# Two cross-attentions and a dense layer on one core: interleaved statistics, one chain of scalars per period, attention weights turned first, an unrolled program

## The chip, the cores and the metric

The kernel runs on one core of a Trainium2 chip. The metric is device microseconds of one execution, and the figure of a kernel is the median of its runs. Period, pair, chain and such words are explained below. The engines are TensorE (PE), VectorE (DVE), ScalarE (ACT), GpSimd (POOL) and SyncE (SP), which here only issues DMAs.

## The reference

For each of 64 batches there is a text x (128 x 256), an audio context c and a video side f (128 x 128 each). All is float32.

```
ln(z, g, b) = (z - mean(z)) * rsqrt(var(z) + 1e-5) * g + b      # over the last axis
cma(x, z) : q = ln(x) @ Wq + bq;  k = ln(z) @ Wk + bk;  v = ln(z) @ Wv + bv
            softmax(q k^T / 16) v @ Wo + bo
y   = cma_a(x, c) + cma_v(x, f) + x
out = ln(y) @ fc_W + fc_b + y
```

So every batch needs four normalisations (x, c, f, y), each over 128 rows, two softmaxes and one dense layer.

## The kernel before

Work goes in pairs of batches, 32 of them, and every engine has its own program of periods. In period t TensorE, for instance, transposes xn and cn of pair t+1, makes the scores of pair t, the weighted context, and y of pair t-1, and the dense layer of pair t-3, and transposes yn of pair t-2 at the end. The first and last periods are written out; those between run in a hardware loop of four periods a round (`run_periods`, L202). The order in each period is written by hand, and every engine works strictly in that order; semaphores that count pairs tie the engines together.

Weights are folded once at the start (`m`, `o`, `f2`), each split into a high part in the float32r format and the low rest. In the steady part the same is done to activations: ScalarE copies a bank to a high part (xT_hi, acT_hi, yT_hi), VectorE subtracts for the low part (xT_lo L691, acT_lo L581, yT_lo L576).

A normalisation goes through three engines:
- VectorE: `bn_stats` on each batch's row block (L704 for x, L709 for c and f, L625 for y), then `bn_aggr` to mean and variance (L718, L595): six aggregates for x, c and f of pair t+3 and two for y of pair t-2.
- GpSimd: `norm_scalars` (L302), a chain of four small dependent steps: add eps (L306), power -1/2 (L308), mean times rstd (L310), one less that (L312). It runs once per period on the six columns of pair t+2 (two batches each of x, c and f) and once on the two columns of y, pair t-2. Each step waits for the one before by a semaphore. Then GpSimd applies scale and offset to c and f (L342, four steps, cn), and last, after waiting for inv_sum of pair t, multiplies the exponentials by it (L349, attn).
- ScalarE: scale and offset for x (L422, xn) and y (L449, yn).

In the early periods nothing is different on GpSimd: the order is input chain, y chain (from period 2), cn, attn. ScalarE copies the turned xn first and then the turned attn (L411, attnT). TensorE turns xn (L867), then attn of the pair before (L790), then cn (L878), then scores (L854).

x stays in `x_all` for all pairs; raw c and f, cn and y have rings of four. SP, per period, stores the result of pair t-4 (L272) once VectorE has added it (L602), then loads pair t+5, which waits until cn of the pair four back was read from the ring.

Names below: L616 adds y = bank_y + x; L571 takes the maxima of the scores; L435 on ScalarE the exponentials with their sums; L587 inverts the sums.

## Time and profile before

| | us |
|---|---|
| median of 3 runs | 275.44 (275.28 to 275.99) |
| profiled execution | 275.55 |
| its span | 273.8 |

| engine | busy us | share of the span |
|---|---|---|
| TensorE | 266.1 | 97% |
| VectorE | 229.8 | 84% |
| ScalarE | 215.3 | 79% |
| GpSimd | 190.4 | 70% |

The profiled execution has its own time; the span is the part from its first to its last recorded instruction, and 1.75 us lie around it. Busy time counts only instructions that compute; waiting for a semaphore and issuing DMAs are left out. Instructions of an engine overlap a little at their joints, so the distance between two starts is a shorter and better measure of what one occupies than its duration.

### The profile page before, as it was taken

Reading aid. Unit: us, or ns where it says so; the run is one execution under the profiler, and the core shown is the slowest. Engines: PE = TensorE matmul, PEld = TensorE weight load, DVE = VectorE, ACT = ScalarE, POOL = GpSimd, SP = SyncE. Lnnn points to the kernel's source line nnn. Section 1 sums busy time; section 2 is a strip of 40 time slices with the busy share of each in tenths; the row PEclk is TensorE's granted clock in tenths of the full one; section 3 lists DMA queues with packets and bytes.
Section 4 is the critical chain, followed back from the end, with each engine's and each line's share of the span. In section 5 each row is a group of like instructions: output and inputs, shape, how many; then the busy total and the mean of one; then the engine's idle time right before and its main releaser. Section 6 shows DMA issues by size and latency. Waiting matters only on the chain.

```text
span 273.8 us, 7661 instructions
## 1 busy us (share of the span) xinstructions
PE 266.1 (97%) x2254; PEld 260.8 (95%) x2254; DVE 229.8 (84%) x766; ACT 215.3 (79%) x596; POOL 190.4 (70%) x424
## 2 busy tenths in 40 slices
PE   7799999999999999999999999999999999999995
PEld 7687899999999999999999999999999999999985
DVE  3776889888898889888988898888989898866784
ACT  2667898889888888889888888898888888896841
POOL 1589598777778777777787777777787777772330
PEclk9999999999999999999999999999999999999999
DMA  6963220344343232333332223433332221111104
GB/s 184 324 202 102 78 80 20 97 116 120 115 115 97 61 110 78 115 115 115 115 107 87 75 89 102 115 115 115 113 105 84 83 76 38 41 41 40 40 2 153
DMA packets 36882, 27.22 MB, mean 99 GB/s; under 512 B 2305, under 2 KB 36865, under 8 KB 36866
## 3 DMA queue, kind: packets, MB, share of 16 engines
q1 hardware_dynamic: 36866, 27.03, 33.0%
q8 instruction: 7, 0.11, 0.2%
q14 instruction: 9, 0.07, 0.1%
HBM read 18.63 MB, written 8.39 MB: 99 GB/s over the span
## 4 chain that ended last, share of the span: by engine, by line
PE 85%; POOL 4%; issue 3%; DVE 2%; ACT 2%; DMA 2%; SPq 1%; DVEq 0%; POOLq 0%; ACTq 0%
PE bank_s L854 10%; PE bank_ac L893 9%; PE bank_y L928 5%; PE bank_u L913 5%; PE bank_u L908 5%; PE bank_y L924 5%; PE bank_f L829 5%; PE bank_y L923 5%; PE bank_f L841 5%; PE bank_u L909 5%; PE bank_f L828 5%; PE bank_cT L878 5%; PE bank_pT L790 5%; PE bank_xT L867 5%; PE bank_ac L811 5%
## 5 line engine op out<-in xcount | busy, mean ns | idle before, releaser
L349 POOL TENSOR_TENSOR attn<-exps,inv_sum 128x512 f32<-128x512 f32 x31 | 32.2, 1040 | 38.7 <-DVE inv_sum L587 38.6
L342 POOL TENSOR_SCALAR cn<-raw,in_rstd,in_offset 128x128 f32<-128x128 f32 x128 | 56.2, 452 | 0.4
L435 ACT ACTIVATE exps<-bank_s,neg_max 128x128 f32<-128x128 f32 x128 | 45.1, 372 | 1.1 <-DVE neg_max L571 1.1
L308 POOL TENSOR_TENSOR in_rstd<-in_var_eps,minus_half 128x6 f32<-128x6 f32 x32 | 42.3, 1322 | 2.5
L401 ACT ACTIVATE yT_hi<-bank_ac 128x512 fp32r<-128x512 f32 x28 | 16.7, 598 | 32.9 <-PE bank_ac L811 32.9
L422 ACT ACTIVATE xn<-x_all,in_offset,in_rstd 128x256 f32 (+1 forms) x64 | 35.4, 614 | 2.9 <-POOL in_offset L312 2.9
L449 ACT ACTIVATE yn<-y,y_offset,y_rstd 128x256 f32<-128x256 f32 x63 | 35.1, 623 | 1.9 <-POOL y_offset L312 1.9
L908 PE MATMUL bank_u<-xT_hi,m_hi 128*128 128x256 f32 x128 | 35.8, 302 | 0.0
L854 PE MATMUL bank_s<-cT,uT 128*128 128x128 f32 x256 | 33.9, 276 | 0.0
L893 PE MATMUL bank_ac<-attnT,cn 128*128 128x128 f32 x256 | 33.9, 276 | 0.0
L923 PE MATMUL bank_y<-o_hi,acT_hi 128*128 128x256 f32 x126 | 32.7, 282 | 0.2 <-ACT acT_hi L429 0.2
L909 PE MATMUL bank_u<-xT_hi,m_lo 128*128 128x256 f32 x128 | 32.9, 280 | 0.0
L924 PE MATMUL bank_y<-o_lo,acT_hi 128*128 128x256 f32 x126 | 32.4, 280 | 0.0
L893 PEld LDWEIGHTS bank_ac<-attnT,cn 128*128 128x128 f32 x256 | 31.2, 192 | 0.1
L854 PEld LDWEIGHTS bank_s<-cT,uT 128*128 128x128 f32 x256 | 31.1, 192 | 0.1
L828 PE MATMUL bank_f<-f_hi,yT_hi 128*128 128x256 f32 x120 | 31.0, 281 | 0.0
L829 PE MATMUL bank_f<-f_lo,yT_hi 128*128 128x256 f32 x120 | 30.8, 279 | 0.0
L571 DVE TENSOR_REDUCE neg_max<-bank_s 128x4 f32<-128x512 f32 x32 | 22.1, 691 | 8.3 <-PE bank_s L854 7.6
L581 DVE TENSOR_TENSOR acT_lo<-bank_ac,acT_hi 128x512 fp32r<-128x512 f32 x32 | 22.1, 690 | 6.9 <-ACT acT_hi L429 6.9
L709 DVE BATCH_NORM_STATS2 in_bn<-raw 128x6 f32<-128x128 f32 x128 | 27.5, 278 | 0.0
L435 ACT ACTIVATION_READ_ACCUMULATOR exps<-bank_s,neg_max 128x1 f32 x128 | 27.2, 213 | 0.0
L616 DVE TENSOR_TENSOR y<-bank_y,x_all 128x512 f32<-128x512 f32 x31 | 21.4, 690 | 6.8 <-PE bank_y L928 6.5
(150 smaller groups left out, 771.8 us busy)
## 6 DMA issues: line engine op xcount, KB each, us to landing
x_all<-in_x SPq DMA_DIRECT2D x32, 256.0 KB, 2.9
out<-result SPq DMA_DIRECT2D x31, 256.0 KB, 2.2
raw<-in_ctx SPq DMA_DIRECT2D x32, 128.0 KB, 2.8
raw<-in_fside SPq DMA_DIRECT2D x32, 128.0 KB, 3.0
wq<-in_Wq SPq DMA_DIRECT2D x2, 256.0 KB, 3.2
wkv<-in_Wkv SPq DMA_DIRECT2D x2, 256.0 KB, 5.2
wo<-in_Wo SPq DMA_DIRECT2D x1, 512.0 KB, 5.8
wf<-in_fc_W SPq DMA_DIRECT2D x1, 256.0 KB, 5.9
```

Of the source, the lines that this page charges most:

```text
L308: pool.tensor_tensor(rstd, var_eps, minus_half[:, 0:rows], ALU.pow).then_inc(rstd_done, 1)
L342: last = pool.tensor_scalar(cn[:, r, a, b, :], raw[:, r, a, b, :], in_rstd[:, w, i:i + 1], in_offset[:, w, i:i + 1], ALU.mult, ALU.add)
L422: last = act.activation(xn[:, w, b, :], x_all[:, bass.ds(t + 2, 1), b, :], ACT.Identity, bias=in_offset[:, w, b:b + 1], scale=in_rstd[:, w ...
L435: last = act.activation(exps[:, w, i, :], bank_s[:, i * P:(i + 1) * P], ACT.Exp, bias=neg_max[:, w, i:i + 1], accum_out=exp_sum[:, w, i:i ...
L828: pe.matmul(o, yT_hi[slot][:, k, b, :], f_hi[:, k, :], start=(k == 0), stop=False)
L829: pe.matmul(o, yT_hi[slot][:, k, b, :], f_lo[:, k, :], start=False, stop=False)
L854: last = pe.matmul(bank_s[:, at:at + P], uT[:, slot, a, b, :], cT[:, slot, a, b, :], start=True, stop=True)
L893: last = pe.matmul(bank_ac[:, i * P:(i + 1) * P], cn[:, (s - 1) % RING, i // 2, i % 2, :], attnT[:, v, i, :], start=True, stop=True)
L908: pe.matmul(u, m_hi[:, a, k, :], xT_hi[v][:, k, :], start=(k == 0), stop=False)
L909: pe.matmul(u, m_lo[:, a, k, :], xT_hi[v][:, k, :], start=False, stop=False)
L923: pe.matmul(o, acT_hi[v][:, 2 * a + b, :], o_hi[:, a, :], start=(a == 0), stop=False)
L924: pe.matmul(o, acT_hi[v][:, 2 * a + b, :], o_lo[:, a, :], start=False, stop=False)
```

## The change

- bn_stats reads a pair with the two batches interleaved, so that the "even" and "odd" statistics of one call are those of the two batches; one call for x, one each for c and f, one for y. There is no bn_aggr (the last pair's y excepted): the sums of squares go to the chain as they are, with eps times the count added before the power and the root of the count multiplied in after it.
- One chain of scalars on GpSimd per period, over up to eight columns: x, c and f of pair t+3 and y of pair t-2. It has five steps.
- cn is made of pair t+3 in period t; in periods 0 and 1 attn goes ahead of the chain, from period 2 on it stands behind cn.
- VectorE's input statistics are those of pair t+4.
- From period 3 on TensorE turns attn before xn, and ScalarE copies it before xn.
- cn has a ring of six, x a ring of eight instead of all pairs; the load waits for y too, and is issued ahead of the store.
- All periods are written out, no loop is left.

```diff
+CN_RING = 6
+X_RING = 8
...
-        def run_periods(eng, period, behind, ahead, skip=0, before={}):
-
-
-
-            first = behind + skip
-            rounds = (PAIRS - ahead - first) // RING
-            after = first + rounds * RING
-            for t in range(-ahead, first):
+        def run_periods(period, behind, ahead, before={}):
+
+            for t in range(-ahead, PAIRS + behind):
                 before.get(t, lambda: None)()
-                period(t, t)
-            with eng.Fori(first, after - RING + 1, RING) as base:
-                for j in range(RING):
-                    period(base + j, first + j)
-            for t in range(after, PAIRS + behind):
-                period(t, t)
-
+                period(t)
+
+        def y_chain(p):
+
+            return p + 5
 
...
-            def load(p, s):
+            def load(p):
 
                 wait_pairs(sp, cn_ready, p - RING + 1)
-                arrived = loaded[s % RING]
-                sp.dma_start(x_all[:, bass.ds(p, 1), :, :], x_pairs[bass.ds(p, 1)].rearrange("p s b d -> s p b d")).then_inc(arrived, 16)
-                sp.dma_start(raw[:, s % RING, 0, :, :], c_pairs[bass.ds(p, 1)].rearrange("p s b d -> s (p b) d")).then_inc(arrived, 16)
-                sp.dma_start(raw[:, s % RING, 1, :, :], f_pairs[bass.ds(p, 1)].rearrange("p s b d -> s (p b) d")).then_inc(arrived, 16)
-
...
+            def period(t):
                 if is_pair(t + 5):
-                    load(t + 5, s + 5)
+                    load(t + 5)
+                if is_pair(t - 4):
+                    store(t - 4)
 
...
-            def norm_scalars(p, mv, mv_done, var_eps, var_done, rstd, rstd_done, prod, prod_done, offset, ready):
-
-                pool.wait_ge(mv_done, p + 1)
-                rows = var_eps.shape[1]
-                pool.tensor_tensor(var_eps, mv[:, :, 1], eps[:, 0:rows], ALU.add).then_inc(var_done, 1)
-                pool.wait_ge(var_done, p + 1)
-                pool.tensor_tensor(rstd, var_eps, minus_half[:, 0:rows], ALU.pow).then_inc(rstd_done, 1)
-                pool.wait_ge(rstd_done, p + 1)
-                pool.tensor_tensor(prod, mv[:, :, 0], rstd, ALU.mult).then_inc(prod_done, 1)
-                pool.wait_ge(prod_done, p + 1)
-                pool.tensor_tensor(offset, one[:, 0:rows], prod, ALU.subtract).then_inc(ready, 1)
-
...
+            def norm_scalars(k, first, after):
+
+                w, r, cols = k % 2, k % RING, slice(first, after)
+                wait_pairs(pool, xn_ready, min(k - 3, PAIRS))
+                wait_pairs(pool, yn_ready, k - 8)
+                if first < 6:
+                    pool.wait_ge(in_bn_done, k + 1)
+                squares = stats[:, w].rearrange("p i b s -> p (i b) s")[:, cols, 2]
+                mean = stats[:, w].rearrange("p i b s -> p (i b) s")[:, cols, 1]
+                add, root = counts_eps[:, cols], counts_root[:, cols]
+                if after > 6 and k == y_chain(PAIRS - 1):
+                    pool.wait_ge(last_mv_done, 1)
+                    squares, mean, add, root = last_mv[:, :, 1], last_mv[:, :, 0], eps[:, :], one[:, 0:2]
+                elif after > 6:
+                    pool.wait_ge(y_bn_done, k - y_chain(0) + 1)
+                pool.tensor_tensor(var_eps[:, w, cols], squares, add, ALU.add).then_inc(var_done, 1)
+                pool.wait_ge(var_done, k + 1)
+                pool.tensor_tensor(power[:, w, cols], var_eps[:, w, cols], minus_half[:, cols], ALU.pow).then_inc(power_done, 1)
+                pool.wait_ge(power_done, k + 1)
+                pool.tensor_tensor(rstd[:, r, cols], power[:, w, cols], root, ALU.mult).then_inc(rstd_done, 1)
+                pool.wait_ge(rstd_done, k + 1)
+                pool.tensor_tensor(mean_rstd[:, w, cols], mean, rstd[:, r, cols], ALU.mult).then_inc(prod_done, 1)
+                pool.wait_ge(prod_done, k + 1)
+                pool.tensor_tensor(offset[:, r, cols], one[:, cols], mean_rstd[:, w, cols], ALU.subtract).then_inc(norm_ready, 1)
+
+            def normalise_c(p):
+                r = p % RING
+                pool.wait_ge(norm_ready, p + 1)
+                wait_pairs(pool, ac_done, p - CN_RING + 1)
+                for a in range(2):
+                    for b in range(2):
+                        i = 2 + 2 * a + b
+                        last = pool.tensor_scalar(cn[:, p % CN_RING, a, b, :], raw[:, r, a, b, :],
+                                                  rstd[:, r, i:i + 1], offset[:, r, i:i + 1], ALU.mult, ALU.add)
+                last.then_inc(cn_ready, 1)
+
...
             pool.wait_ge(half_made, 1)
 
-            def period(t, s):
-                if is_pair(t + 2):
-                    p, w = t + 2, s % 2
-                    wait_pairs(pool, xn_ready, p - 1)
-                    in_norm_scalars(p, w)
-
-                    pool.wait_ge(in_norm_ready, p + 1)
-                    wait_pairs(pool, ac_done, p - 3)
-
-                if is_pair(t - 2):
-                    y_norm_scalars(t - 2, s % 2)
-                if is_pair(t + 2):
-                    w, r = s % 2, (s + 2) % RING
-                    for a in range(2):
-                        for b in range(2):
-                            i = 2 + 2 * a + b
-                            last = pool.tensor_scalar(cn[:, r, a, b, :], raw[:, r, a, b, :], in_rstd[:, w, i:i + 1],
-                                                      in_offset[:, w, i:i + 1], ALU.mult, ALU.add)
-                    last.then_inc(cn_ready, 1)
-                if is_pair(t) and not is_last(t):
-                    w = s % 2
-                    pool.wait_ge(inv_ready, t + 1)
-                    wait_pairs(pool, pT_done, t - 1)
-                    pool.tensor_tensor(attn[:, w], exps[:, w], inv_sum[:, w].unsqueeze(2).to_broadcast([P, 4, P]),
-                                       ALU.mult).then_inc(attn_ready, 1)
-
-            run_periods(pool, period, 2, 2)
+            def period(t):
+                if t in (0, 1):
+                    normalise_attn(t)
+                norm_scalars(t + 3, 0 if is_pair(t + 3) else 6, 8 if is_pair(t - 2) else 6)
+                if is_pair(t + 3):
+                    normalise_c(t + 3)
+                if 2 <= t < PAIRS - 1:
+                    normalise_attn(t)
+
+            run_periods(period, 2, 3)
 
...
                 if is_pair(t - 3):
                     yn_high(t, v)
+                if 3 <= t < PAIRS - 1:
+                    take_attnT(t, v)
                 if is_pair(t + 1):
                     xn_high(t, v)
-                if is_period(t, -1):
+                if t == -1:
                     make_m_hi()
-                if is_period(t, 1):
+                if t == 1:
                     make_f_hi()
-                if is_pair(t - 1):
+                if t in (1, 2):
...
-            def wait_y_stats(p):
-                dve.wait_ge(y_bn_done, p + 1)
-                wait_pairs(dve, y_norm_ready, p - 1)
-
-            def aggregate_y(w):
+            def aggregate_last_y():
+                dve.wait_ge(last_bn_done, 1)
                 for b in range(2):
-                    last = dve.bn_aggr(y_mv[:, w, b, :], y_bn[:, w, b, :])
-                last.then_inc(y_mv_done, 1)
-
-            def add_result(p, s):
-                w = s % 2
+                    last = dve.bn_aggr(last_mv[:, b, :], last_bn[:, b, :])
+                last.then_inc(last_mv_done, 1)
+
+            def x_stats(p):
+                dve.wait_ge(loaded[p % X_RING], 48 * (p // X_RING + 1))
+                wait_pairs(dve, norm_ready, p - 1)
+                dve.bn_stats(stats[:, p % 2, 0].rearrange("p b s -> p (b s)"),
+                             x_ring[:, p % X_RING].rearrange("p b d -> p d b"))
+
+            def raw_stats(p):
+                for a in range(2):
+                    last = dve.bn_stats(stats[:, p % 2, 1 + a].rearrange("p b s -> p (b s)"),
+                                        raw[:, p % RING, a, :, :].rearrange("p b d -> p d b"))
+                last.then_inc(in_bn_done, 1)
+
...
+            def y_stats(p):
                 dve.wait_ge(y_ready, p + 1)
-                for b in range(2):
-                    last = dve.bn_stats(y_bn[:, s % 2, b, :], y[:, s % RING, b, :])
-                last.then_inc(y_bn_done, 1)
+                wait_pairs(dve, norm_ready, y_chain(p) - 1)
+                dve.bn_stats(stats[:, y_chain(p) % 2, 3].rearrange("p b s -> p (b s)"),
+                             y[:, p % RING].rearrange("p b d -> p d b")).then_inc(y_bn_done, 1)
 
...
-                if is_pair(t + 3):
-                    dve.wait_ge(loaded[(s + 3) % RING], 12 * (t + 3 - (s + 3) % RING) + 48)
-                    for b in range(2):
-                        dve.bn_stats(in_bn[:, v, b, :], x_all[:, bass.ds(t + 3, 1), b, :])
+                if t <= -3:
+                    x_stats(t + 4)
+                    raw_stats(t + 4)
+                if t == -1:
+                    x_stats(2)
+                    raw_stats(2)
+                if t >= -1 and is_pair(t + 4):
+                    x_stats(t + 4)
                 if is_pair(t - 1):
                     ac_low(t, v)
-                if is_pair(t + 3):
-                    for i in range(4):
-                        last = dve.bn_stats(in_bn[:, v, 2 + i, :], raw[:, (s + 3) % RING, i // 2, i % 2, :])
-                    last.then_inc(in_bn_done, 1)
-
-                    wait_pairs(dve, in_norm_ready, t + 3 - 1)
-                    dve.wait_ge(in_bn_done, t + 3 + 1)
+                if t >= -1 and is_pair(t + 4):
+                    raw_stats(t + 4)
                 if is_pair(t):
                     invert_sums(t, w)
-                if is_pair(t + 3):
-                    for i in range(6):
-                        last = dve.bn_aggr(in_mv[:, v, i, :], in_bn[:, v, i, :])
-                    last.then_inc(in_mv_done, 1)
                 if is_pair(t - 1):
-                    add_y(t - 1, s - 1)
-
-            run_periods(dve, period, 4, 3, skip=2, before={-2: make_k2T, 0: scale_f, 1: fold_f})
+                    add_y(t - 1)
+
+            run_periods(period, 4, 4, before={-3: make_k2T, 0: scale_f, 1: fold_f})
 
...
+                w, v = t % 2, (t + 1) % 2
+                if 3 <= t < PAIRS - 1:
+                    turn_attn(t - 1, v)
                 if is_pair(t + 1):
...
-                if is_pair(t - 1) and not is_last(t) and not is_last(t - 1):
+                if t in (1, 2):
                     turn_attn(t - 1, v)
                 if is_pair(t + 1):
```

## Rows read from the trace of the kernel before

**Rows 1.** Page, busy tenths in 40 slices: TensorE, and its granted clock
```profile
PE   7799999999999999999999999999999999999995
...
PEclk9999999999999999999999999999999999999999
```

**Rows 2.** Page, the chain that ended last, share of the span by engine
```profile
PE 85%; POOL 4%; issue 3%; DVE 2%; ACT 2%; DMA 2%; SPq 1%; DVEq 0%; POOLq 0%; ACTq 0%
```

**Rows 3.** Timeline, TensorE: start us, us, engine, line, op, out<-in, count, [idle before]
```profile
37.56 0.66 PE L811 MATMUL bank_ac<-ident,yn 128*128 128x128 f32 x4 [0.37 <-ACT yn L449]
...
38.92 0.60 PE L878 MATMUL bank_cT<-ident,cn 128*128 128x128 f32 x4
...
45.37 0.60 PE L811 MATMUL bank_ac<-ident,yn 128*128 128x128 f32 x4
...
131.16 0.60 PE L867 MATMUL bank_xT<-ident,xn 128*128 128x128 f32 x4
...
239.37 0.60 PE L811 MATMUL bank_ac<-ident,yn 128*128 128x128 f32 x4
...
247.13 0.60 PE L811 MATMUL bank_ac<-ident,yn 128*128 128x128 f32 x4
```

**Rows 4.** Timeline, VectorE, early periods and a loop head
```profile
7.62 0.75 DVE L704 BATCH_NORM_STATS2 in_bn<-x_all 128x6 f32<-128x256 f32 x2 [3.17 <-DMA raw<-in_fside]
...
9.19 0.51 DVE L718 BATCH_NORM_AGGREGATE in_mv<-in_bn 128x2 f32<-128x6 f32 x6
...
29.17 0.86 DVE L709 BATCH_NORM_STATS2 in_bn<-raw 128x6 f32<-128x128 f32 x4
30.12 0.18 DVE L587 RECIPROCAL inv_sum<-exp_sum 128x4 f32<-128x4 f32 x1
...
123.65 0.69 DVE L602 TENSOR_TENSOR result<-bank_f,y 128x512 f32<-128x512 f32 x1 [0.29 <-DVE y_bn L625]
```

**Rows 5.** Timeline, GpSimd, early periods and one attn of the steady part
```profile
9.85 0.20 POOL L306 TENSOR_TENSOR in_var_eps<-in_mv,eps 128x6 f32<-128x6 f32 x1 [8.38 <-DVE in_mv L718]
10.13 1.35 POOL L308 TENSOR_TENSOR in_rstd<-in_var_eps,minus_half 128x6 f32<-128x6 f32 x1
...
23.32 0.20 POOL L306 TENSOR_TENSOR in_var_eps<-in_mv,eps 128x6 f32<-128x6 f32 x1
...
25.57 2.25 POOL L342 TENSOR_SCALAR cn<-raw,in_rstd,in_offset 128x128 f32<-128x128 f32 x4
30.38 1.04 POOL L349 TENSOR_TENSOR attn<-exps,inv_sum 128x512 f32<-128x512 f32 x1 [2.56 <-DVE inv_sum L587]
...
33.75 0.19 POOL L306 TENSOR_TENSOR y_var_eps<-y_mv,eps 128x2 f32<-128x2 f32 x1 [0.22 <-POOL in_offset L312]
...
35.26 1.74 POOL L342 TENSOR_SCALAR cn<-raw,in_rstd,in_offset 128x128 f32<-128x128 f32 x4
37.00 1.04 POOL L349 TENSOR_TENSOR attn<-exps,inv_sum 128x512 f32<-128x512 f32 x1
...
129.10 1.04 POOL L349 TENSOR_TENSOR attn<-exps,inv_sum 128x512 f32<-128x512 f32 x1 [1.15 <-DVE inv_sum L587]
```

**Rows 6.** Groups of instructions: the power; busy us, mean ns of one, idle before
```profile
L308 POOL TENSOR_TENSOR in_rstd<-in_var_eps,minus_half 128x6 f32<-128x6 f32 x32 | 42.3, 1322 | 2.5
...
L308 POOL TENSOR_TENSOR y_rstd<-y_var_eps,minus_half 128x2 f32<-128x2 f32 x32 | 22.3, 696 | 2.5
```

**Rows 7.** Waits, whole span: us in total, times, longest us
```profile
POOL attn L349 <- DVE inv_sum L587: 38.6, 29, 3.2
...
PE bank_cT L746 <- DMA wkv<-in_Wkv: 1.3, 1, 1.3
```

**Rows 8.** Timeline, GpSimd, the last y chain
```profile
265.38 0.19 POOL L306 TENSOR_TENSOR y_var_eps<-y_mv,eps 128x2 f32<-128x2 f32 x1 [1.61 <-DVE y_mv L595]
```

**Rows 9.** Timeline, a steady period: low part of ac, and its reader's weight load
```profile
135.09 0.69 DVE L581 TENSOR_TENSOR acT_lo<-bank_ac,acT_hi 128x512 fp32r<-128x512 f32 x1 [0.17 <-ACT acT_hi L429]
...
136.04 0.30 PEld L928 LDWEIGHTS bank_y<-o_hi,acT_lo 128*128 128x128 f32 x2
```

More of the change, by code:

```diff
@@ L235, in is_last @@
         def is_last(p):
-            return isinstance(p, int) and p == PAIRS - 1
+            return p == PAIRS - 1
         def y_bank(p, b):
@@ L295, in _ @@
             pool.memset(eps[:, :], EPS)
+            for rows, n in ((slice(0, 2), DT), (slice(2, 6), P), (slice(6, 8), DT)):
+                pool.memset(counts_eps[:, rows], EPS * n)
+                pool.memset(counts_root[:, rows], float(n) ** 0.5)
             pool.memset(one[:, :], 1.0)
@@ L493, in period @@
                 if is_pair(t + 2) and early:
-                    normalise_x(t, w)
-                if is_period(t, 2):
-                    normalise_y(t, s)
+                    normalise_x(t)
+                if t == 2:
+                    normalise_y(t)
                 if is_pair(t + 1):
                     take_uT(t, v)
-                if is_pair(t - 2) and not is_period(t, 2):
-                    normalise_y(t, s)
-            run_periods(act, period, 3, 2, before={-2: make_q2T, -1: make_v2T})
+                if is_pair(t - 2) and not t == 2:
+                    normalise_y(t)
+            run_periods(period, 3, 2, before={-2: make_q2T, -1: make_v2T})
         @block.vector
@@ L939, in period @@
                     dense(t - 3, v)
-                if is_pair(t - 2) and not is_last(t) and not is_period(t, PAIRS) and not is_period(t, PAIRS + 1):
+                if is_pair(t - 2) and not is_last(t) and not t == PAIRS and not t == PAIRS + 1:
                     turn_yn(t - 2, w)
-            run_periods(pe, period, 3, 1, skip=1, before={1: make_f_means_o})
+            run_periods(period, 3, 1, before={1: make_f_means_o})
 def flat(ap):
```

241 lines of the change are left out of this document (117 added, 124 removed).

## The prediction

> **What bounds the kernel now.** I read the page's slices first: TensorE shows nines from the third of 40 slices on, and its granted clock is at full speed in all of them [rows 1]; the thin places are the two ends. The chain of waits says the same: 85% of it is TensorE [rows 2]. Then TensorE's timeline [rows 3]. The transposes of yn (L811) close a period of the kernel. They start at 37.56, then at 45.37, and at 247.13: 26 periods of 7.76 us from 45.37 on, without a hole. So the middle is TensorE's own work, and the span is (when TensorE gets through period 2) + that + the tail. An edit on another engine counts only where it moves the first or the last, or makes TensorE wait in the middle.
>
> **Removed: aggregates and loops.** Period t is the program's t. VectorE loses eight aggregates per period (six take 0.51 us), and eight bn_stats become four over the same number of elements. The four over 128 columns take 0.86 us together, the two over 256 take 0.75 [rows 4]; so two calls more cost about 0.1, and x, c and f together are done 0.2 us sooner. VectorE shows a loop head as 0.29 us before `result` (L602) at 123.65 [rows 4]. In the middle all of this is worth nothing, as TensorE sets the pace.
> The Trainium skill ("Runtime: NRT & Kernel Launch", Instruction fetch mechanics) says that a taken branch outside the fetched window stalls an engine, and that kernels therefore prefer to be unrolled. The trace agrees for VectorE (0.29 us at 123.65); for TensorE it shows nothing of it: the period between 239.37 and 247.13, past the loop, is 7.76 us as the mean over all is [rows 3]. With VectorE's five heads on the path the sum below would be 1.5 us lower.
>
> **The new GpSimd chain.** Before, a six-column chain of four steps takes 2.25 us up to the start of its cn (23.32 to 25.57), a two-column one 1.51 us (33.75 to 35.26), four cn steps 1.74 us, attn 1.04 us [rows 5]. The fifth step of the new chain, times the root of the count, is a small one: 0.28 us from start to start (9.85 to 10.13) [rows 5]. The power takes 1.32 us over six columns, 0.70 over two [rows 6]: 0.157 us a column, 1.63 over eight. Eight columns stand in no row; from below they cost the 1.32 of six, from above 2.02, both calls in turn; I take 1.63, because both known widths lie on that line. So six columns: 2.25 + 0.28 = 2.53; eight: 2.53 + 0.31 = 2.84. Where an input and a y chain ran (3.76) that saves 0.9 us per period, and the middle has no use for it: GpSimd sat 38.6 us, 29 times, waiting for inv_sum before attn [rows 7]. Turning attn ahead of xn asks for it 0.44 us sooner; it ended at 129.10 + 1.04 = 130.14, and TensorE started the group that stood in that place at 131.16 [rows 3, 5]. That 1 us hides it; without it the new order would cost up to 0.44 us in each of 27 periods.
>
> **Start, up to attn of pair 1.** The first statistics are ready 0.2 us sooner and the aggregates' 0.51 us goes: GpSimd starts at about 9.12 instead of 9.85; the fifth step takes 0.28 back [rows 4, 5]. Followed through xn 0, v2T, low m and u 0, TensorE runs 0.3 to 0.4 us ahead; at period 1 I keep 0.3. VectorE's new order takes in pair 3 at period -1, 1.3 us more, ahead of the low part of x 1; it fits where aggregates and a wait stood, and uncovered it would take the 0.3 back. In period 1 inv_sum starts at 30.12, right behind the raw statistics (29.17 + 0.86 = 30.03) [rows 4]: it was held by them and not by the exponentials. With shorter statistics and the shift it starts near 29.6, and attn 1 at 29.85 instead of 30.38.
>
> **The step that decides: GpSimd in period 2.** Its input chain now runs one pair further ahead (pair t+3 in period t, before t+2), while periods 0 and 1 put attn in front: attn 1, chain 4, cn 4; then in period 2 chain 5 joined with y 0, cn 5, and only then attn 2. Before, one input chain, one y chain and one cn stood between attn 1 and the end of attn 2: 30.38 to 38.04, 7.66 us [rows 5]. Now stand two input chains and two cn: 1.04 (attn 1) + 2.53 + 1.74 + 2.84 + 1.74 + 1.04 (attn 2) = 10.93, less 0.03 at each joint where the next starts early, 10.8 us. So attn 2 ends at 29.85 + 10.8 = 40.65. GpSimd idles 2.56 us ahead of attn 1 [rows 5], but chain 4 is queued behind attn 1 and can't use that time. TensorE feels it twice. The joined chain hands over y 0 at about 29.85 + 1.0 + 2.5 + 1.7 + 2.8 = 37.85 instead of 35.26; yn 0 takes ScalarE 1.1 us, so L811 starts near 39.0, with TensorE out of work since 37.19 - 0.45 = 36.74 [rows 3]. Then period 3 opens with the transposes of attn 2, at about 40.75. Two groups of transposes of 0.44 us later (attn, xn) cT 4 starts at 41.6; before, it started at 38.92 [rows 3]. That is **+2.7 us**, and as the middle is seamless TensorE work, nothing of it comes back. From then on GpSimd has 5.6 us of work in 7.76, so it doesn't recur. The power's bounds move this by -0.3 to +0.4; the cn at 25.57 took 2.25 us [rows 5], and another like it would add 0.5.
>
> **DMAs, rings.** SP issues the load of t+5 ahead of the store of t-4, three DMAs each either way; the new wait on y_ready concerns the pair eight back, added two periods earlier; cn is written a period sooner. The statistics of t+4 want a load issued a full period before. That distance hides it; if a load came late, VectorE would hold low parts and maxima behind it.
>
> **Tail.** The last pair keeps bn_aggr and gets the fifth step (times one): +0.28 on the chain that starts at 265.38 [rows 8] and ends in the last turning of yn, where TensorE has about 0.2 us in hand: +0.1 us. The other tail chains swap 0.25 of aggregates for 0.28.
>
> **Sum.** +2.7 + 0.1 = +2.8 on the profiled execution's 275.55 us (span 273.8 and 1.75 around it), which stands 0.1 above the median of 275.44: 278.35, and 278.2 from the median. I say **278.3**. Its own range, from the power and one contended cn, is 277.4 to 279.5.
>
> **Rivals.**
> *Interleaved reads are slow.* The new bn_stats step through SBUF by 1 KB (512 bytes in c and f), so that even and odd elements are the two batches. No large strided read is in the trace: from below it costs what a contiguous one does, from above it is open. At twice the time per element each 512 elements cost 0.37 us (half of 0.75) to 0.53 more: about 1 us in the first pair, 0.5 before attn 1; and in the middle low ac, which ran 135.09 to 135.78 and whose reader loads weights at 136.04 [rows 9], comes 0.3 to 0.4 us later, 0.1 us too late per period: 27 x 0.1 = 2.7. With my +2.8 that is +7: 282.5. From about 2.2 times the time per element on VectorE becomes the bound.
> The Trainium skill ("SBUF — State Buffer", the cacheline note under the DMA port swizzle) states that reads that move to a new 16-byte line at every element pay a penalty. No run here shows it yet. I give this rival 0.14.
> *TensorE's clock falls in the new hole.* 2.3 and 1.3 us idle with 0.4 us of work between. Against it: the 1.3 us wait for wkv left the clock at full speed [rows 1, 7]. If 2 to 6 us of work ran at 1.2 GHz instead of 2.4, +1 to +3: 280.5. 0.06.
> *The GpSimd line is covered.* For no loss, attn 1 to attn 2 must take 8.1 us and not 10.8; attn 1 would have to be released 2.7 us sooner, and inv_sum ahead of it is held by ScalarE's exponentials. Then only the 0.45 at the start is left: 275.0, no change. 0.08.
> *The other side: loop heads and starts are on the path.* With the line covered too, 0.45 + 1.5 us (five heads of 0.29) come off: 273.5. It decides from TensorE's period on, which would have to fall below 7.76 us once unrolled; 239.37 to 247.13 says it doesn't [rows 3]. 0.08.
>
> **Chances.** Forecast 0.64, strided reads 0.14, clock 0.06, covered 0.08, heads 0.08. 0.3% (0.8 us) is about what a measurement tells from no change. Faster by more 0.09, within 0.09, slower 0.82. The range reaches from the covered case to most of the strided one: 275.2 to 282.6.
>
> **What would show it.** After: the transposes of yn 0 waiting for ScalarE until near 39, those of attn 2 waiting for GpSimd until near 40.8; GpSimd gapless from attn 1 to attn 2; TensorE's period 7.76 us; the power over eight columns 1.63 us; bn_stats over 512 elements 0.7 us (1.2 if strides cost). I am wrong if TensorE reaches cT 4 before 40 us, or if its period isn't 7.76.

## The result, and the profile after

The kernel after takes 279.01 us (median of 4 runs, 278.62 to 280.69) against 275.37 us for the kernel before (4 runs beside it, 275.28 to 275.99). The ratio is 1.014, with a 95% interval of 1.009 to 1.019: slower, by 3.6 us between the medians. The profiled execution is the quickest of the four: 278.62 us with a span of 276.8. That is 3.1 us above the profiled one before (275.55), and the account below is of the 3.0 us between the two spans.

The page of the kernel after: busy tenths of TensorE, its granted clock, and the shares of the chain that ended last.
```profile
PE   7799959999999999999999999999999999999995
...
PEclk9999988999999999999999999999999999999999
...
PE 83%; POOL 10%; issue 2%; DMA 1%; DVE 1%; SPq 1%; ACT 1%; DVEq 0%; POOLq 0%
```
Beside [rows 1] two things are new, both near the sixth slice (34.6 to 41.5 us): a five in TensorE's nines, and two eights in the clock. GpSimd's share of the chain has gone from 4% [rows 2] to 10%. The rest of TensorE's row looks as before, so the page points to one place near the start of the kernel.

TensorE's timeline of the kernel after (start us, us, engine, line, operation, out<-in, count, [idle before and who ended it]):
```profile
36.09 0.40 PE L929 MATMUL bank_y<-o_hi,acT_lo 128*128 128x256 f32 x2
38.67 0.66 PE L809 MATMUL bank_ac<-ident,yn 128*128 128x128 f32 x4 [2.18 <-ACT yn L449]
40.40 1.12 PE L788 MATMUL bank_pT<-ident,attn 128*128 128x128 f32 x4 [1.08 <-POOL attn L337]
41.31 1.06 PE L868 MATMUL bank_xT<-ident,xn 128*128 128x128 f32 x4
42.17 1.06 PE L879 MATMUL bank_cT<-ident,cn 128*128 128x128 f32 x4
43.02 1.15 PE L854 MATMUL bank_s<-cT,uT 128*128 128x128 f32 x8
...
49.06 0.60 PE L809 MATMUL bank_ac<-ident,yn 128*128 128x128 f32 x4
...
250.13 0.60 PE L809 MATMUL bank_ac<-ident,yn 128*128 128x128 f32 x4
```
TensorE is out of work at 36.49, waits 2.18 us for yn 0, transposes it ("turns" it, as the forecast says), and waits 1.08 us more for attn 2: the two holes of the forecast. cT 4 starts at 42.17 and not at 38.92 [rows 3], and the next turning of yn, that of yn 1, at 49.06 and not at 45.37: +3.69. From 49.06 to 250.13 lie 26 periods of 7.733 us in the mean, not 7.76, so the difference shrinks to 3.00 at 250.13 (before: 247.13). That is the whole of the 3.0 us of span.

The same place in windows of 2 us (busy time and count of TensorE's matmuls, its weight loads, VectorE, ScalarE, GpSimd; granted clock; DMA share; GB/s):
```profile
36.00:38.00 2.00, 0.49 (x5) 0.28 (x3) 1.50 (x3) 0.48 (x1) 1.66 (x5) 1.00 0.78 239
38.00:40.00 2.00, 0.66 (x4) 0.42 (x4) 0.01 (x1) 1.69 (x4) 2.00 (x5) 0.95 0.04 11
40.00:42.00 2.00, 1.60 (x8) 1.60 (x9) 0.68 (x1) 0.44 (x1) 1.92 (x3) 0.50 0.66 197
42.00:44.00 2.00, 2.00 (x14) 2.00 (x13) 0.69 (x1) 1.49 (x4) 1.66 (x6) 0.70 0.23 65
44.00:46.00 2.00, 2.00 (x20) 2.00 (x19) 1.58 (x3) 1.74 (x6) 0.93 (x3) 1.00 0.00 0
```
Between 36 and 40 us TensorE has 1.15 us of matmuls; then the granted clock is 0.50, the 1.2 GHz level, and by 44 us it is back at 2.4 GHz. At the low level a group of four transposes takes 0.86 us from start to start (41.31 to 42.17), where at full clock it takes 0.44. This is what the forecast had named as a rival, and it comes on top.

GpSimd's timeline of the kernel after:
```profile
8.82 0.21 POOL L312 TENSOR_TENSOR var_eps<-stats,counts_eps 128x6 f32<-128x6 f32 x1 [7.26 <-DVE stats L605]
...
29.46 1.04 POOL L337 TENSOR_TENSOR attn<-exps,inv_sum 128x512 f32<-128x512 f32 x1 [2.07 <-DVE inv_sum L589]
...
33.00 1.76 POOL L329 TENSOR_SCALAR cn<-raw,rstd,offset 128x128 f32<-128x128 f32 x4
34.72 0.20 POOL L312 TENSOR_TENSOR var_eps<-stats,counts_eps 128x8 f32<-128x8 f32 x1
...
37.29 0.20 POOL L320 TENSOR_TENSOR offset<-one,mean_rstd 128x8 f32<-128x8 f32 x1
37.59 1.75 POOL L329 TENSOR_SCALAR cn<-raw,rstd,offset 128x128 f32<-128x128 f32 x4
39.31 1.04 POOL L337 TENSOR_TENSOR attn<-exps,inv_sum 128x512 f32<-128x512 f32 x1
```
From 29.46 (attn 1) to 40.35 (end of attn 2) GpSimd has no hole (the chains between are left out here): 10.89 us, in [rows 5] 7.66. The joined chain gives out y 0's scalars at 37.49, ScalarE needs 1.09 us for yn 0, and TensorE's first wait ends at 38.67.

The groups of instructions of the kernel after (busy us, mean ns of one | idle before, releaser):
```profile
L314 POOL TENSOR_TENSOR power<-var_eps,minus_half 128x8 f32<-128x8 f32 x27 | 44.2, 1637 | 2.1
...
L605 DVE BATCH_NORM_STATS2 stats<-raw 128x6 f32<-128x256 f32 x64 | 24.4, 423 | 0.0
L600 DVE BATCH_NORM_STATS2 stats<-x_ring 128x6 f32<-128x512 f32 x32 | 22.5, 704 | 3.1 <-DMA raw<-in_fside 2.9 <-POOL offset L320 0.2
```
The power over eight columns took 1.637 us for a forecast 1.63, a bn_stats over 512 elements 0.704 us for a forecast 0.7.

### The profile page after: what moved, and what is told of

Same layout as the page of the kernel before. It is cut to its first block, busy times and chain, and to the rows that moved or that the text cites. A ratio compares the mean times of both kernels' runs of the same rounds, so it can differ in the third digit from the quotient of the medians.

```text
span 276.8 us, 6803 instructions
## 1 busy us (share of the span) xinstructions
PE 266.3 (96%) x2254; PEld 261.1 (94%) x2254; DVE 206.4 (75%) x385; ACT 216.0 (78%) x596; POOL 174.1 (63%) x359
## 4 chain that ended last, share of the span: by engine, by line
PE 83%; POOL 10%; issue 2%; DMA 1%; DVE 1%; SPq 1%; ACT 1%; DVEq 0%; POOLq 0%
PE bank_s L854 9%; PE bank_ac L894 9%; PE bank_y L929 5%; PE bank_pT L788 5%; PE bank_y L924 5%; PE bank_y L925 5%; PE bank_f L839 5%; PE bank_f L826 5%; PE bank_f L827 5%; PE bank_u L910 5%; PE bank_u L909 5%; PE bank_u L914 5%; PE bank_xT L868 5%; PE bank_cT L879 5%; PE bank_ac L809 4%; POOL cn L329 4%
## 5 line engine op out<-in xcount | busy, mean ns | idle before, releaser
L329 POOL TENSOR_SCALAR cn<-raw,rstd,offset 128x128 f32<-128x128 f32 x128 | 56.5, 456 | 3.3
L314 POOL TENSOR_TENSOR power<-var_eps,minus_half 128x8 f32<-128x8 f32 (+2 forms) x37 | 54.3, 1468 | 2.9
L449 ACT ACTIVATE yn<-y,offset,rstd 128x256 f32<-128x256 f32 x63 | 35.2, 623 | 3.9 <-POOL offset L320 3.9
L422 ACT ACTIVATE xn<-x_ring,offset,rstd 128x256 f32<-128x256 f32 x64 | 35.3, 613 | 3.1 <-POOL offset L320 3.1
L627 DVE TENSOR_TENSOR y<-bank_y,x_ring 128x512 f32<-128x512 f32 x31 | 21.4, 692 | 18.5 <-PE bank_y L929 18.5
L312 POOL TENSOR_TENSOR var_eps<-stats,counts_eps 128x8 f32<-128x8 f32 (+2 forms) x36 | 7.3, 203 | 42.1 <-DVE stats L636 34.8
L694 DVE TENSOR_TENSOR xT_lo<-bank_xT,xT_hi 128x512 fp32r<-128x512 f32 x32 | 22.1, 692 | 14.3 <-ACT xT_hi L405 14.1
L578 DVE TENSOR_TENSOR yT_lo<-bank_ac,yT_hi 128x512 fp32r<-128x512 f32 x28 | 19.4, 692 | 12.1 <-ACT yT_hi L400 12.1
```

The costliest lines, as they stand in the source:

```text
L314: pool.tensor_tensor(power[:, w, cols], var_eps[:, w, cols], minus_half[:, cols], ALU.pow).then_inc(power_done, 1)
L329: last = pool.tensor_scalar(cn[:, p % CN_RING, a, b, :], raw[:, r, a, b, :], rstd[:, r, i:i + 1], offset[:, r, i:i + 1], ALU.mult, ALU.add)
L422: last = act.activation(xn[:, w, b, :], x_ring[:, (t + 2) % X_RING, b, :], ACT.Identity, bias=offset[:, r, b:b + 1], scale=rstd[:, r, b:b ...
```

## Experiments

Each ratio is against runs of the kernel before, made beside the experiment on the same chip: median 275.44 us for e1 to e4, 275.33 for e5 to e8, 275.25 for e9 to e11, 275.33 for e12. "Turning of yn 1" is the transposes of yn that stand at 45.37 in [rows 3]; it is the first turning of yn behind the holes.

### 1. Is it GpSimd's order in periods 1 and 2?

**e1_attn_early**: the kernel after, with attn of periods 1 and 2 ahead of cn and behind the chain that feeds TensorE.
```diff
-                if t in (0, 1):
+                if t == 0:
                     normalise_attn(t)
                 norm_scalars(t + 3, 0 if is_pair(t + 3) else 6, 8 if is_pair(t - 2) else 6)
+                if t in (1, 2):
+                    normalise_attn(t)
                 if is_pair(t + 3):
                     normalise_c(t + 3)
-                if 2 <= t < PAIRS - 1:
+                if 3 <= t < PAIRS - 1:
                     normalise_attn(t)
```


> The changed kernel with one thing moved on GpSimd in periods 1 and 2: chain 4, attn 1, cn 4, and chain 5 with y 0, attn 2, cn 5 (attn of pair 1 behind the chain, attn of pair 2 ahead of cn). If the queue of two chains and two cn between attn 1 and attn 2 made the loss: chain 4 runs in the 2.07 us in which GpSimd waited, y 0 is normalised near 35.5 instead of 37.5, attn 2 ends near 37.5 instead of 40.35, TensorE idles under 0.7 us there, its clock stays up, and the time is 278.6 - 2.9 (hole) - 1.0 (clock) = about 274.7, some 0.7 under the kernel before. If instead the later start came from the new statistics or the rings, attn 2 moves but the time stays near 278 to 279.

Measured: 274.32 us (8 runs, 274.01 to 275.40), ratio 0.9974 [0.9958, 0.9991]. TensorE's timeline of e1:
```profile
36.78 0.66 PE L811 MATMUL bank_ac<-ident,yn 128*128 128x128 f32 x4 [0.26 <-ACT yn L451]
37.27 0.60 PE L790 MATMUL bank_pT<-ident,attn 128*128 128x128 f32 x4
...
44.62 0.60 PE L811 MATMUL bank_ac<-ident,yn 128*128 128x128 f32 x4
...
245.68 0.60 PE L811 MATMUL bank_ac<-ident,yn 128*128 128x128 f32 x4
```
GpSimd's timeline of e1, attn 1 and attn 2:
```profile
29.75 1.04 POOL L337 TENSOR_TENSOR attn<-exps,inv_sum 128x512 f32<-128x512 f32 x1
...
36.04 1.04 POOL L337 TENSOR_TENSOR attn<-exps,inv_sum 128x512 f32<-128x512 f32 x1 [0.78 <-DVE inv_sum L591]
```
The chain of pair 4 now stands in the 2 us that GpSimd had spent idle ahead of attn 1, and attn 1 starts only 0.3 us later (29.75 for 29.46). attn 2 ends at 37.08; the hole ahead of attn 2 is gone and 0.26 us are left ahead of yn 0, where the kernel before has 0.37 [rows 3]. The moved lines alone make 4.7 us between the medians of e1 and of the kernel after, and e1 is quicker than the kernel before by a quarter of a per cent. Both profiled executions start VectorE's first statistics at 7.30, so their turnings of yn 1 can be set side by side: 44.62 and 49.06, 4.44 us, of which section 2 puts 1.36 down to the clock. The queue is worth the other 3.1.

**e8_attn1_only**: attn moved in period 1 alone. **e12_attn2_only**: moved in period 2 alone, ahead of cn 5.
```diff
# e8, against after
-                if t in (0, 1):
+                if t == 0:
...
+                if t == 1:
+                    normalise_attn(t)
# e12, against after
+                if t == 2:
+                    normalise_attn(t)
...
-                if 2 <= t < PAIRS - 1:
+                if 3 <= t < PAIRS - 1:
```


> The changed kernel with half of what e1 moves: attn 1 goes between chain 4 and cn 4, while attn 2 stays behind cn 5. Chain 4 then runs in GpSimd's wait for inv_sum. By the sum of the queue, y 0 comes at 35.3 as in e1 and attn 2 ends at 38.1 instead of 37.1, so TensorE loses 1.0 us to e1: 275.3, clock up. If both moves are needed for more than their own microsecond (the clock falls, or a second hole opens), above 276.

> The changed kernel with the other half of what e1 moves: attn 2 goes ahead of cn 5, attn 1 stays in front of chain 4. The first hole (yn 0, 2.2 us) stays, the second (attn 2, 1.3 us) goes: attn 2 ends near 38.5 and its transposes follow those of yn 0 at once. From the execution of e3 whose clock stayed up (277.5) less 1.3: 276.2. If a hole of 2.2 us by itself brings the clock down, 1.0 to 1.4 more: 277.4. If it takes both holes: 276.2 in all runs.

Measured: e8 275.31 us (10 runs, 274.58 to 275.84), ratio 0.9999 [0.9988, 1.0010]; e12 276.28 us (7 runs, 275.61 to 277.92), ratio 1.0045 [1.0021, 1.0068]. TensorE's timeline of e8:
```profile
36.80 0.66 PE L811 MATMUL bank_ac<-ident,yn 128*128 128x128 f32 x4 [0.26 <-ACT yn L451]
38.17 0.66 PE L790 MATMUL bank_pT<-ident,attn 128*128 128x128 f32 x4 [0.70 <-POOL attn L337]
```
and of e12:
```profile
38.64 0.66 PE L811 MATMUL bank_ac<-ident,yn 128*128 128x128 f32 x4 [2.17 <-ACT yn L451]
39.13 0.60 PE L790 MATMUL bank_pT<-ident,attn 128*128 128x128 f32 x4
```
Each order takes away its own hole. Chain 4 ahead of attn 1 removes the wait for yn 0 (and shortens the other to 0.70); attn 2 ahead of cn 5 removes the wait for attn alone. The two waits are separate costs of one queue. All three expectations on the order came out within 0.4 us (274.7, 275.3 and 276.2 expected).

**e7_longer_queue_before**: the kernel before, given a second six-column chain and four cn steps in period 2 (their results are used by nobody), and nothing else of the change. The lines below leave out the function itself, a copy of the chain and of the four steps that writes unused tiles.
```diff
...
+                if is_period(t, 2):
+                    one_more_chain_and_cn(s)
                 if is_pair(t - 2):
...
-            run_periods(pool, period, 2, 2)
+            run_periods(pool, period, 2, 2, skip=1)
```


> The kernel before with the suspected cost by itself: in period 2 GpSimd does one more six-column chain and one more set of four cn steps into unused tiles, between the input chain and the y chain. 4.0 us more ahead of y 0 and attn 2. If GpSimd's queue there is what TensorE waits for: y 0 handed over near 39.3 instead of 35.3, attn 2 done near 42.0 instead of 38.0, TensorE reaches cn 4 near 42.5 instead of 38.9, later by 3.6, and 0 to 1.4 us more where the clock falls: 279.0 to 280.4. If the middle could give it back: 275.4.

Measured: 279.88 us (5 runs, 278.55 to 280.45), ratio 1.0175 [1.0158, 1.0192]. TensorE's timeline of e7:
```profile
39.71 0.66 PE L831 MATMUL bank_ac<-ident,yn 128*128 128x128 f32 x4 [3.09 <-ACT yn L469]
41.33 0.65 PE L810 MATMUL bank_pT<-ident,attn 128*128 128x128 f32 x4 [0.52 <-POOL attn L369]
```
The loss can be put into the kernel before: the same two waits, with the same releasers, and a time inside the expected 279.0 to 280.4. So the GpSimd queue is shown as the cause from both sides.

### 2. What does the clock take?

**e2_kept_busy**: the kernel after, with transposes of the identity around the turning of yn 0, so that TensorE works through the holes.
```diff
+            def keep_busy(count):
+                for _ in range(count):
+                    pe.transpose(bank_f[:, 0:P], ident[:, :], ident[:, :])
...
+                if t == 2:
+                    keep_busy(18)
                 if is_pair(t - 2) and not is_last(t) and not t == PAIRS and not t == PAIRS + 1:
                     turn_yn(t - 2, w)
+                if t == 2:
+                    keep_busy(10)
```


> The changed kernel with 28 more transposes of the identity on TensorE into a bank that is free then: 18 ahead of the turning of yn 0 and 10 behind it, about 2.0 and 1.1 us in the two holes of 2.2 and 1.3 us. Nothing they make is used. Two parts of the loss are told apart: the wait (2.2 us net) stays, the low clock goes if it was idleness that brought it. Theory of two parts: the groups of transposes after the hole take 0.44 us again instead of 0.86, granted clock 1.00 throughout, 278.6 - 1.4 = 277.2 and less spread between runs. Rival, the clock is not the hole's doing or costs nothing: 278.6 to 279, groups still at 0.86.

Measured: 278.27 us (4 runs, 277.99 to 279.04), ratio 1.0118 [1.0092, 1.0145]. TensorE's timeline of e2:
```profile
36.28 2.13 PE L859 MATMUL bank_f<-ident 128*128 128x128 f32 x18
38.62 0.66 PE L809 MATMUL bank_ac<-ident,yn 128*128 128x128 f32 x4 [0.21 <-ACT yn L449]
39.11 1.26 PE L859 MATMUL bank_f<-ident 128*128 128x128 f32 x10
40.35 0.66 PE L788 MATMUL bank_pT<-ident,attn 128*128 128x128 f32 x4
...
47.65 0.60 PE L809 MATMUL bank_ac<-ident,yn 128*128 128x128 f32 x4
```
attn 2 is turned at the same time as in the kernel after (40.35 for 40.40), but the turning of yn 1 comes at 47.65 instead of 49.06. From one to the other it is 7.30 us instead of 8.66: the low clock costs 1.36 us there. The granted clock of e2 is 1.00 through this stretch. The time was expected at 277.2 and missed that by 1.1 us: the median is only 0.7 us below that of the kernel after, and with four runs each the two aren't told apart (ratios to the kernel before 1.0092 to 1.0145, and 1.0094 to 1.0185). At the last turning of yn the profiled executions still stand 1.45 us apart (269.38 and 270.83); then VectorE's timeline of e2 has
```profile
273.33 0.42 DVE L622 TENSOR_TENSOR result<-bank_y,y 128x256 f32<-128x256 f32 x1 [1.34 <-DMA out<-result]
```
a wait for an earlier store. In the kernel after and in e3 the same instruction waits 0.19 and 0.18 us, for TensorE, though e3 is as early (269.72). Whether all runs of e2 had this wait, one profile can't tell, and one run of e2 took 279.04 us at a mean granted clock of 1.0, which the clock can't explain.

**e3_x_all**: a ring of 32 x tiles instead of 8 (all of x stays; the tiles behind it move up by 48 KB a partition). It was meant for section 3, and its profile serves here too.
```diff
-X_RING = 8
+X_RING = 32
```


> The changed kernel with the ring of x as long as the number of pairs (32 instead of 8), so that each tile behind it lies 48 KB further up, as before, and no load waits for y. The period of TensorE in the changed kernel alternates between 7.69 and 7.78 us, 7.735 in the mean, against 7.76 before. If it is where the tiles lie, all periods return to 7.76 and the time is 0.7 us more (279.3). If it is the order of the work or what runs beside it, nothing changes (278.6).

Measured: 278.91 us (4 runs, 277.52 to 280.72), ratio 1.0158 [1.0119, 1.0198], against 279.01 us with the ring of eight: the ring's length makes no difference that the runs tell. But its profiled execution is the quickest of its four, 277.52 us, and kept the clock at 1.0. TensorE's timeline of e3:
```profile
39.02 0.66 PE L809 MATMUL bank_ac<-ident,yn 128*128 128x128 f32 x4 [2.15 <-ACT yn L449]
40.74 0.66 PE L788 MATMUL bank_pT<-ident,attn 128*128 128x128 f32 x4 [1.06 <-POOL attn L337]
41.23 0.60 PE L868 MATMUL bank_xT<-ident,xn 128*128 128x128 f32 x4
41.67 0.60 PE L879 MATMUL bank_cT<-ident,cn 128*128 128x128 f32 x4
...
48.04 0.60 PE L809 MATMUL bank_ac<-ident,yn 128*128 128x128 f32 x4
```
Same holes, full clock, 7.30 us again from attn 2 to yn 1. So the holes make the low clock likely and not certain. The mean granted clocks of the runs fit: in the kernel after 0.994, 0.994, 0.992 and 0.981 for 278.62, 278.68, 279.35 and 280.69 us; in e3 1.0, 0.992, 0.994 and 0.988 for 277.52, 278.82, 278.99 and 280.72 us; in e7 1.0 for 278.55 us and 0.994 for the four around 280. That is 11 runs of 13. A lower mean is also seen without these holes, but seldom: in none of 69 runs of the kernel before (all 0.998 or more), and in one run each of e5, e9 and e10 (0.993 or 0.994), each the longest of its kernel. So e12, with one hole of 2.17 us and one low run of seven (0.992, 277.92 us), doesn't show whether one such hole brings the clock down.

### 3. Where does the shorter period come from?

The kernel after has a period of 7.733 us in the mean (7.69 and 7.78 in turn), and the forecast stood on 7.76. Two parts of the change were put into the kernel before, each alone.

**e4_turned_first**: attn turned and copied ahead of xn from period 3 on. **e5_before_unrolled**: no hardware loops.
```diff
# e4, TensorE; the same on ScalarE for take_attnT
+                turned_first = not isinstance(t, int) or 3 <= t < PAIRS - 1
+                if turned_first:
+                    turn_attn(t - 1, v)
                 if is_pair(t + 1):
...
-                if is_pair(t - 1) and not is_last(t) and not is_last(t - 1):
+                if is_pair(t - 1) and not turned_first and not is_last(t) and not is_last(t - 1):
                     turn_attn(t - 1, v)
# e5
-            first = behind + skip
-            rounds = (PAIRS - ahead - first) // RING
-            after = first + rounds * RING
-            for t in range(-ahead, first):
+            for t in range(-ahead, PAIRS + behind):
                 before.get(t, lambda: None)()
-                period(t, t)
-            with eng.Fori(first, after - RING + 1, RING) as base:
-                for j in range(RING):
-                    period(base + j, first + j)
-            for t in range(after, PAIRS + behind):
                 period(t, t)
```


> The kernel before with one edit: from period 3 on TensorE turns attn ahead of xn and ScalarE copies it ahead of xn. By my forecast this is free: attn is there 0.9 us before it is asked for, 275.4. If the order is what shortens every second period, the period alternates here too and the time is 274.7. If the order costs (attn late for TensorE), the period grows by up to 0.44 us and the time by up to 12 us.

> The kernel before with every period written out (no hardware loop), and nothing else. Forecast's own theory: no loop head is on TensorE's path, so 275.4 and periods of 7.76. Rival (loop heads on the path, or unrolled code that TensorE runs faster): the periods fall to 7.735 in the mean as in the changed kernel and five heads of 0.29 us go, 273.9 to 274.7. Fetching the longer program could also cost: then above 275.8.

Measured: e4 275.22 us (10 runs, 274.64 to 275.84), ratio 0.9998 [0.9985, 1.0010]; e5 275.04 us (10 runs, 274.80 to 276.16), ratio 0.9996 [0.9985, 1.0007]. Both have 26 periods of 7.76 us. So neither alone is the cause, and neither has a worth that the runs can tell from nothing, as forecast.

The suspicion then fell on where the tiles lie. The statistics, the joined chain and the longer ring of cn were not put into the kernel before by themselves. **e6_tiles_32_bytes_up** is e1 with one unused tile of 32 bytes per partition ahead of acT_hi; **e9_before_tiles_up** is the kernel before with the same line; **e10_xT_up_too** is e1 with one such tile ahead of xT_hi and one ahead of exps; **e11_weights_at_64** is e1 with one ahead of m_hi (the weights) and one ahead of x_ring.
```diff
# e6 and e9
         attnT = sb("attnT", [P, 2, 4, P])
+        moved_up = sb("moved_up", [P, 8])
         acT_hi = [sb(f"acT_hi{s}", [P, 4, P], F32R) for s in range(2)]
# e10
+        moved_up = sb("moved_up", [P, 8])
         xT_hi = [sb(f"xT_hi{s}", [P, KT, 2 * P], F32R) for s in range(2)]
...
+        moved_back = sb("moved_back", [P, 8])
         exps = sb("exps", [P, 2, 4, P])
# e11
+        moved_up = sb("moved_up", [P, 8])
         m_hi = sb("m_hi", [P, 2, KT, P], F32R)
...
+        moved_back = sb("moved_back", [P, 8])
         x_ring = sb("x_ring", [P, X_RING, 2, DT])
```


> The kernel of e1 with an unused tile of 32 bytes per partition ahead of acT_hi, so that acT_hi, acT_lo, yn, yT_hi and yT_lo begin at a multiple of 64 bytes as in the kernel before, where they begin 32 bytes past one in the changed kernel. If this place makes every second period 7.69 instead of 7.78, all periods go back to 7.76 and the time is 0.7 us more, 275.0. If not, periods alternate as before and the time is 274.3.

> The kernel before with an unused tile of 32 bytes per partition ahead of acT_hi and no other edit: acT_hi, acT_lo, yn, yT_hi and yT_lo begin 32 bytes past a multiple of 64, as in the changed kernel. If this place alone shortens TensorE's periods: every second one 7.69, mean 7.735, 26 x 0.025 = 0.7 us less and 0.2 less in the tail, 274.5. If it also takes the shorter statistics or the new order beside it: 7.76 and 275.3.

> The kernel of e1 with xT_hi, xT_lo, cT and uT 32 bytes further up as well (a second 32-byte tile ahead of exps keeps acT_hi and yT_hi 32 bytes past a multiple of 64). If the place of a float32r operand sets the pace wherever it is read, the eight matmuls of u speed up in some periods as those of y and f do, and the time falls below 274.3, to 273.8 at best. If only acT and yT are concerned: 274.3.

> The kernel of e1 with the folded weights m, o and f (high and low parts) 32 bytes further up, at a multiple of 64, and all tiles behind them where they are in e1 modulo 64. In e1 both operands of y and f lie 32 bytes past; in e6 only the weights did, and the gain was gone. If two operands must lie alike: periods of 7.77 again, 275.2. If the activations' place alone decides: 7.69 and 7.78 as in e1, 274.3.

Measured; "period" is the time between the turnings of yn 26 periods apart, divided by 26. The three columns of bytes are the places of the tiles past a multiple of 64, as worked out from the order and sizes of the tiles in the program, each starting at a multiple of 32 bytes; no profile shows an address.

| kernel | m, o, f | xT, cT, uT | acT, yT | turnings of yn | period | median us (ratio) |
|---|---|---|---|---|---|---|
| before | 32 | 32 | 0 | 45.37, 247.13 | 7.760 | 275.4 |
| e9 (before) | 32 | 32 | 32 | 44.73, 248.22 | 7.827 | 277.14 (1.0080 [1.006, 1.010]) |
| after | 32 | 0 | 32 | 49.06, 250.13 | 7.733 | 279.01 |
| e1 | 32 | 0 | 32 | 44.62, 245.68 | 7.733 | 274.32 |
| e3 (48 KB up from x on) | 32 | 0 | 32 | 48.04, 249.10 | 7.733 | 278.91 |
| e6 (e1) | 32 | 0 | 0 | 44.57, 246.71 | 7.775 | 275.29 (0.9998 [0.9988, 1.0008]) |
| e10 (e1) | 32 | 32 | 32 | 44.60, 247.74 | 7.813 | 276.29 (1.0050 [1.0031, 1.0068]) |
| e11 (e1) | 0 | 0 | 32 | 44.76, 247.12 | 7.783 | 275.79 (1.0022 [1.0011, 1.0032]) |

TensorE's timeline of the kernel before, one period on from 45.37 [rows 3] (the first matmul of u, of y and of the dense layer f, and the next turning of yn):
```profile
48.82 0.36 PE L908 MATMUL bank_u<-xT_hi,m_hi 128*128 128x256 f32 x1
...
50.32 0.28 PE L923 MATMUL bank_y<-o_hi,acT_hi 128*128 128x256 f32 x1
...
51.72 0.28 PE L828 MATMUL bank_f<-f_hi,yT_hi 128*128 128x256 f32 x1
...
53.13 0.60 PE L811 MATMUL bank_ac<-ident,yn 128*128 128x128 f32 x4
```
and of e9, the largest effect:
```profile
44.73 0.60 PE L812 MATMUL bank_ac<-ident,yn 128*128 128x128 f32 x4
...
48.18 0.36 PE L909 MATMUL bank_u<-xT_hi,m_hi 128*128 128x256 f32 x1
...
49.69 0.28 PE L924 MATMUL bank_y<-o_hi,acT_hi 128*128 128x256 f32 x1
...
51.12 0.28 PE L829 MATMUL bank_f<-f_hi,yT_hi 128*128 128x256 f32 x1
...
52.56 0.60 PE L812 MATMUL bank_ac<-ident,yn 128*128 128x128 f32 x4
...
248.22 0.60 PE L812 MATMUL bank_ac<-ident,yn 128*128 128x128 f32 x4
```
One unused line costs 1.9 us in the kernel before and 1.0 us in e1, and 26 periods of TensorE come out 1.7 and 1.1 us longer, with no wait in between. The period goes with the places and with nothing else that was varied: it is 7.760 in e4, e5 and e7 as in the kernel before, and 7.733 in e1, e2, e3, e8 and e12 as in the kernel after, where e3 has all of these tiles 48 KB further up. That the placement sets the pace is shown by that. That it alone made the step from 7.760 to 7.733 is likely and not shown, as no run has the one kernel's work with the other's places.

The difference lies in the float32r matmuls alone. From the turning of yn to the first matmul of u, all fp32, the kernel before and e9 both take 3.45 us (45.37 to 48.82, 44.73 to 48.18). y and f take 1.40 and 1.41 us in the kernel before, 1.43 and 1.44 in e9.

The rule stays open. "An operand at 32 past a multiple of 64 is slow" fits none of the table as a whole (moving acT and yT from 0 to 32 costs 0.067 us a period in e9, moving them from 32 to 0 costs 0.042 in e6). The expectations of e9 and e10 were wrong in sign; e6 and e11 came out near the 7.76 and 7.77 that they give for an effect of places. Places can't be all of it either: in the kernel after, e1 and e8 the period that follows the turning of yn 1 is a short one (49.06 to 56.75 in the kernel after, 7.69), in e2, e3 and e12 a long one (47.65 to 55.43 in e2, 7.78), though every tile lies where it lay but for e3's 48 KB. Something that these kernels don't share decides which of two periods is the short one.

## Why the prediction was right, and where it was off

- **GpSimd's queue from attn 1 to attn 2**: forecast 10.8 us, measured 10.89, with its parts (power 1.637 us for 1.63, fifth step 0.28, four cn 1.75). e1, e8, e12 and e7 show it as the cause. In e3, where the clock stayed up, the forecast's whole timetable came out: yn 0 turned at 39.02 (forecast 39.0), attn 2 at 40.74 (40.75), cT 4 at 41.67 (41.6).
- **Start**: forecast 0.3 to 0.45 us earlier. In the profiled execution attn 1 started at 29.46 and not at the forecast's 29.85, with GpSimd's first step at 8.82 for 9.12. 0.3 us of that were there before VectorE's first statistics, which wait for a DMA and start at 7.30 instead of 7.62 [rows 4]. That is within what executions differ by: in e9, the kernel before with one unused tile, they start at 6.88, and the turning of yn 1 comes 0.64 us sooner than in the kernel before. So the start term is neither borne out nor refuted.
- **The clock, the term that was mis-sized.** The forecast put it at 0.06 as a case of its own, instead of behind its own likeliest case: the two holes it computed are the rival's condition. Measured 1.36 us in the profiled execution, inside the rival's "+1 to +3"; the runs at 0.981 and 0.988 took some 2 us more again. The argument against it, the 1.3 us wait for wkv that left the clock up, was of one shorter hole. Here 2.18 and 1.08 us lie 0.7 us apart.
- **"If its period isn't 7.76": it is 7.733**, so by the forecast's own sign it was wrong here, and 0.70 us came back over 26 periods. The forecast took the middle as untouched by the change since no instruction of TensorE changed. The new tiles moved others by 32 bytes, which e6 and e9 show to be enough for this size. That TensorE isn't made quicker by the loops' going or by the order is as forecast (e4, e5).
- **The sum.** At yn 1: 2.3 us of queue and start together (3.69 less 1.36) and 1.36 of clock; then -0.70 of pace; tail near 0 for a forecast +0.1: +3.0 of span, for a forecast +2.8. Two terms stand in no line of the forecast's sum, +1.36 and -0.70, and the start came some 0.4 us sooner than forecast, 0.3 of it by an earlier DMA. They nearly cancel: that the queue's part is near is the forecast's doing, that the total is so near is luck. At full clock the same kernel would have been near e3's 277.5. The median lies 0.4 us above the profiled execution, as two of the four runs were longer, at mean granted clocks of 0.992 and 0.981.
- **Strided reads**: free. A bn_stats over the 512 elements of x at a step of 1 KB took 704 ns, where two contiguous ones over 256 took 0.75 us together [rows 4]. Two over 256 elements of c and f at a step of 512 bytes took 0.77 us together (28.53 us in the kernel after), where four contiguous ones over 128 took 0.86 [rows 4]. The Trainium skill ("SBUF — State Buffer", the cacheline note under the DMA port swizzle) states a penalty for accesses that cross to a new line each time; the trace does not show it for VectorE's fp32 reads here. **Loop heads**: VectorE had 0.29 us at a head [rows 4]. In e5 that hole is gone from its timeline, and the time changed by less than its interval. The Trainium skill ("Runtime: NRT & Kernel Launch", Instruction fetch mechanics) says that a taken branch out of the fetched window stalls the engine; VectorE's row agrees, and the stall costs nothing here, as that engine is not the bound.
- **"The middle is worth nothing"**: GpSimd's busy time fell from 190.4 to 174.1 us and VectorE's from 229.8 to 206.4, and with the order mended (e1) TensorE reaches yn 1 only 0.75 us sooner than before, and 0.3 of that is there before VectorE's first statistics. The other 0.70 of e1's 1.45 us at the end is TensorE's shorter period, and with the tiles moved (e6) the time isn't told from that of the kernel before. So the work taken off the two engines made no gain that these runs can show.

## What to carry to other kernels

Where one engine is gapless in the middle, read the edits of all others in the first periods alone. A helper that runs one item further ahead has one item more in its in-order queue there: put it in front of a wait where the queue idles (chain 4 ahead of attn 1), not between the wait and what the bound engine needs next. When such a hole opens, price the clock behind it as part of the same case. And before a difference under 1% is put down to an edit, move the tiles by an unused one and time that: here an unused tile was worth up to 0.8%.

## What the runs showed of the hardware

- The placement of SBUF tiles in steps of 32 bytes changes the pace of gapless float32r matmuls: the same period of work takes 7.733 to 7.827 us, with no wait shown. The fp32 transposes, scores and context of a period keep their 3.45 us.
- Two idle stretches of 2.2 and 1.1 us, 0.7 us apart, were followed by a granted clock of 0.50 for some 3 us in the profiled execution, and by a mean clock below that of the kernel before in 11 of 13 runs, but not in all: e3 and e7 each had one at 1.0. With transposes of the identity through the holes the next groups took 0.44 us (e2).
- GpSimd's power costs 0.157 us a column from two to eight columns (0.70, 1.32, 1.64 us).
